# A reordered transformer stage with a three-pass output projection, and a pipelined last MLP stage

**Profile.** How to read it: one execution, slowest core, us unless ns; L and a number is a source line. 1 busy time by engine, 2 the same in 40 slices (tenths; PEclk the granted TensorE clock), 3 DMA queues, 4 the chain that set the end, 5 groups by cost and what they waited for, 6 DMA issues and landing times. The chain is left out here.

```text
span 5101.5 us, 160385 instructions
## 1 busy us (share of the span) xinstructions
PE 4206.7 (82%) x69250; PEld 2795.4 (55%) x69442; DVE 2997.8 (59%) x4429; ACT 2678.9 (53%) x4886; POOL 2320.4 (45%) x2090
## 2 busy tenths in 40 slices
PE   4868888888888888888888888888888884688866
PEld 2646666666666666666666666666666661222222
DVE  4446565666566666666656665666566554577624
ACT  4235555555555555555555555556555552466643
POOL 0245555555555555555555555555555541111000
PEclk6779999999999999999999999999999996699878
DMA  0022222222222222222222232222222221211000
GB/s 21 3 76 78 57 60 59 61 73 57 62 61 60 75 63 56 67 60 74 56 64 57 56 88 52 61 56 62 65 58 58 59 58 34 31 30 26 14 9 12
DMA packets 161947, 271.56 MB, mean 53 GB/s; under 512 B 40004, under 2 KB 49220, under 8 KB 159972
## 3 DMA queue, kind: packets, MB, share of 16 engines
q1 hardware_dynamic: 161256, 261.39, 20.3%
HBM read 23.96 MB, written 4.19 MB: 6 GB/s over the span
## 5 line engine op out<-in xcount | busy, mean ns | idle before, releaser
L1262 POOL TENSOR_TENSOR tr_qm<-tr_qm,tr_qn 128x1024 f32<-128x1024 f32 x384 | 912.7, 2377 | 816.1 <-DVE tr_qn L1536 816.1
L1651 ACT ACTIVATE tr_sqr<-ps 128x512 f32<-128x512 f32 x768 | 457.8, 596 | 1017.7 <-PE ps L1319 985.8
L1256 POOL TENSOR_TENSOR tr_qm<-tr_qm,tr_rn 128x1024 f32<-128x1024 f32 x384 | 722.7, 1903 | 15.0
L1553 DVE TENSOR_REDUCE tr_nmx<-ps 128x8 f32<-128x512 f32 x384 | 247.5, 686 | 699.8 <-PE ps L1361 678.1
L1533 DVE TENSOR_TENSOR tr_qm<-ps,tr_rope 128x512 f32<-128x512 f32 x768 | 527.3, 687 | 187.7 <-ACT tr_sqr L1651 180.2
L1319 PE MATMUL ps<-tr_whi,tr_xhi 128*128 128x512 f32 x1152 | 557.0, 484 | 48.1 <-POOL tr_wlo L1277 28.0
L1536 DVE TENSOR_TENSOR tr_qn<-ps,tr_rope 128x512 f32<-128x512 f32 x768 | 522.9, 681 | 0.0
L1421 PE MATMUL ps<-ident,tr_qm 128*128 128x128 f32 x3072 | 433.0, 281 | 71.3 <-ACT tr_kt L1695 58.4
L1319 PE MATMUL ps<-tr_wlo,tr_xhi 128*128 128x512 f32 x1152 | 470.4, 408 | 0.4 <-issue 0.3
L1319 PE MATMUL ps<-tr_whi,tr_xlo 128*128 128x512 f32 x1152 | 469.3, 407 | 0.0
L1544 DVE TENSOR_REDUCE tr_ss<-tr_sqr 128x16 f32<-128x1024 f32 x384 | 452.4, 1210 | 0.0
(11 more groups left out here) (216 smaller groups left out, 7411.0 us busy)
## 6 DMA issues: line engine op xcount, KB each, us to landing
tr_v<-tr_tv SPq DMA_DIRECT2D x1152, 128.0 KB
tr_v<-tr_tv SPq DMA_DIRECT2D x672, 64.0 KB
tr_wraw<-in_tr_wqkv SPq DMA_DIRECT2D x6, 1536.0 KB, 6.6
tr_xs<-xa SPq DMA_DIRECT2D x48, 128.0 KB, 2.6
tr_xf<-xa SPq DMA_DIRECT2D x48, 128.0 KB, 2.6
tr_xs<-xa SPq DMA_DIRECT2D x48, 127.8 KB, 3.6
tr_xf<-xa SPq DMA_DIRECT2D x48, 127.8 KB, 3.6
sm_qs<-sm_hi SPq DMA_DIRECT2D x64, 64.0 KB
```

The lines of the kernel that those rows point to most:

```text
L1256: nc.gpsimd.tensor_tensor(x, x, rn[:, n % 2, i, :].unsqueeze(2).broadcast_to([128, HEADS, DH]), ALU.mult).then_inc(scaled, 1)
L1262: nc.gpsimd.tensor_tensor(x, x, qn[:, 2 * i:2 * i + 2, :], ALU.add).then_inc(add_done, 1)
L1651: nc.scalar.activation(sqr[:, i, :], PK[i % 2], ACT.Square).then_inc(sq_done, 1)
```

**Old kernel.**

| what | us |
|---|---|
| time, median of 3 (lowest to highest) | 5069.25 (5062.0 to 5087.86) |
| the profiled execution: its time, its span | 5103.3, 5101.5 |
| busy over the span: TensorE, weight loads, VectorE, ScalarE, GpSimd | 4206.7, 2795.4, 2997.8, 2678.9, 2320.4 |
| from 1200 to 3000 us: score masks (one a tile), so one tile | 88 in 1800, 20.4 each |
| first hidden product of the last MLP on the chain that ended last | 4882.66 |

**Reference program.**

```python
xn = _layernorm(x)                                   # x: 8 sequences x 512 tokens x 128
x = x + retention(xn, ...) + transformer(xn, ...)    # L0
xn = _layernorm(x)
x = x + softmax_attention(xn, ...) + mlp(xn, ...)    # L1

def transformer(x):                                  # DEPTH = 6, 16 heads of 64, window 32
    for i in range(6):
        x = attn_layer(shift_tokens(x), Wqkv[i], q_scale[i], k_scale[i], Wo[i]) + x
        x = ffn_layer(shift_tokens(x), ln_g[i], ln_b[i], W1[i], b1[i], W2[i], b2[i]) + x
    return x

def attn_layer(x, Wqkv, qs, ksc, Wo):
    q, k, v = split(x @ Wqkv)            # per head: l2norm, scale, rotary tables on q and k
    out = local_attention(q, k, v)       # windows of 32, each with the window before it
    return out @ Wo                      # 1024 -> 128

def mlp(x, W_fc, ln_w, ln_b, W_proj):    # 128 -> 512 -> 128, weights cut to -1, 0, 1
    h = gelu(einsum('btd,hd->bth', x, absmean(W_fc)))
    return einsum('bth,dh->btd', layernorm(h, ln_w, ln_b), absmean(W_proj))
```

**Change tried.** Three things change. In the transformer the order of the steps is new on every engine, with the transposes of the result and the feed-forward steps later (result of t - 2, jobs one period later), the q and k transposes between the pieces of other products, and the load of the output weights through the buffer `wraw`. The output projection takes three passes over F32R halves: ScalarE writes the high half of the turned result, VectorE the low half from the same PSUM bank; GpSimd makes the low half of the weights. The last MLP is unrolled in periods that overlap up to four sequences, with F32R halves for the hidden product, pairs summed ahead of mean and variance, Ln and Exp in place of Sqrt and reciprocal, and the scaling behind the output product. (`pick` is now read with a broadcast.)

```diff
 turns, use = [], {}          # TensorE issues in the same order
 for t in range(FIRST_PERIOD, PERIODS):
...
     if is_tile(t):
         turns.append(("max", t))
+    if is_tile(t - 2):
+        turns += [("on", t - 2, 0), ("on", t - 2, 1)]
+    if job(t, 5) is not None:
+        turns.append(("out", job(t, 5)))
     if is_tile(t):
         turns += [("pt", t, 0), ("pt", t, 1)]
+    if is_tile(t + 1):
+        turns += [("qk", t + 1, 0), ("qk", t + 1, 1)]
+    if job(t, 4) is not None:
+        turns += [("gate", job(t, 4), 0), ("val", job(t, 4), 0)]
+    if is_tile(t + 1):
+        turns += [("qk", t + 1, 2), ("qk", t + 1, 3)]
...
-    if is_tile(t + 1):
-        turns += [("qk", t + 1, i) for i in range(4)]
...
     for a in range(PAIRS):                                          # output(h)
-        last = nc.tensor.matmul(bank(("wo", h))[:, 0:2 * TILE], wo[:, a, :], ot[:, a, :],
-                                start=(a == 0), stop=(a == PAIRS - 1))
+        for k, (wt, o) in enumerate(((wohi, othi), (wohi, otlo), (wolo, othi))):
+            last = nc.tensor.matmul(bank(("wo", h))[:, 0:2 * TILE], wt[:, a, :], o[:, a, :],
+                                    start=(a == 0 and k == 0), stop=(a == PAIRS - 1 and k == 2))
...
                 for t in range(FIRST_PERIOD, PERIODS):              # TensorE, transformer
...
+                    if is_tile(t - 2):
+                        turn_result(t - 2, 0)
+                        turn_result(t - 2, 1)
                     if is_tile(t):
                         shift(t)
...
+                    if is_tile(t - 1):
+                        weigh(t - 1)
                     if is_tile(t):
                         weights_across(t, 0)
                         weights_across(t, 1)
+                    if is_tile(t + 1):
+                        turn_qk(t + 1, 0)
+                        turn_qk(t + 1, 1)
+                    if job(t, 4) is not None:
+                        hidden(job(t, 4), 0)
                     if is_tile(t + 1):
                         project_v(t + 1, 0)
+                        turn_qk(t + 1, 2)
+                        turn_qk(t + 1, 3)
+                    if job(t, 4) is not None:
+                        hidden(job(t, 4), 1)
+                    if is_tile(t + 1):
                         project_v(t + 1, 1)
...
+                def low_result(n, f):                               # VectorE, behind rotate(t + 2, 1)
+                    dve.wait_ge(othi_ready, 2 * n + f + 1)
+                    o = (slice(None), slice(4 * f, 4 * f + 4), slice(n % 2 * TILE, (n % 2 + 1) * TILE))
+                    nc.vector.tensor_tensor(otlo[o], bank(("on", n, f)).rearrange("p (i t) -> p i t", t=TILE),
+                                            othi[o].bitcast(FP32), ALU.subtract).then_inc(ot_ready, 1)
...
+                for t in range(PERIODS):                            # TensorE, last MLP
+                    if t and is_seq(t):
+                        hidden(t)
+                    if is_seq(t - 1):
+                        mean(t - 1)
+                    if is_seq(t - 2):
+                        output(t - 2)
+                        variance(t - 2)
...
+                for t in range(PERIODS):                            # VectorE, last MLP
+                    if is_seq(t - 2):
+                        sum_squares(t - 2)
+                    if is_seq(t - 1):
+                        center(t - 1)
+                    if is_seq(t - 3):
+                        final(t - 3)
+                    if is_seq(t - 2):
+                        correction(t - 2)
...
+                for t in range(PERIODS):                            # ScalarE, last MLP
+                    if is_seq(t + 1):
+                        high(t + 1)
+                    if is_seq(t):
+                        gelu(t)
+                    if is_seq(t - 1):
+                        square(t - 1)
+                    if is_seq(t - 2):
+                        nc.scalar.preload_act_table_set("natural_log_exp_and_others")
+                        inverse(t - 2)
```

More of the change, by code:

```diff
@@ L1075, in half @@
         def half(t):
-            return (t - 1) // 2 if is_tile(t - 1) and t % 2 == 0 else None
+            return (t - 2) // 2 if is_tile(t - 2) and t % 2 == 1 else None
         def layer_of(n):
@@ L1151, in load_raw @@
                     if l:
-                        for i in range(3):
-                            sp.wait_ge(wlo_ready[i], l)
+                        sp.wait_ge(wolo_ready, l)
                     sp.dma_start(wraw[:, :], w["tr_wqkv"][l * 128:(l + 1) * 128, :]).then_inc(wraw_loaded, 16)
@@ L1162, in load_wo @@
                 def load_wo(l):
-                    if l:
-                        sp.wait_ge(xb_ready, 2 * SEQS * l)
-                    sp.dma_start(wo[:, :, :].rearrange("p a b -> p (a b)"),
+                    for i in range(3):
+                        sp.wait_ge(wlo_ready[i], l + 1)
+                    sp.dma_start(wraw[:, 0:INNER],
                                  w["tr_wo"][l * 128:(l + 1) * 128, :]).then_inc(wo_loaded, 16)
@@ L1219, in _ @@
                 for t in range(FIRST_PERIOD, PERIODS):
-                    if job(t, 1) is not None:
-                        shifted_xf(job(t, 1))
+                    if job(t, 2) is not None:
+                        shifted_xf(job(t, 2))
                     if (t + 5) % TPS == 0 and (t + 5) // TPS < NJ:
@@ L1224, in _ @@
                     l, rest = divmod(t, SEQS * TPS)
-                    if 0 < l < DEPTH and rest == 1:
+                    if 0 <= l < DEPTH and rest == 0:
                         load_wo(l)
-                    if 0 <= l < DEPTH and rest == 5:
+                    if 0 <= l < DEPTH and rest == 6:
                         if l:
@@ L1301, in _ @@
                         bound(t + 2)
-                    if job(t, 2) is not None:
-                        layer_norm(job(t, 2))
                     if (t + 4) % TPS == 0 and (t + 4) // TPS < NJ:
                         low_x((t + 4) // TPS)
+                    l, rest = divmod(t, SEQS * TPS)
+                    if 0 <= l < DEPTH and rest == 2:
+                        low_wo(l)
                     l, rest = divmod(t + 3, SEQS * TPS)
@@ L1482, in _ @@
                         project(t + 2, 3)
-                    if job(t, 1) is not None:
-                        mean(job(t, 1))
+                    if job(t, 5) is not None:
+                        mlp_output(job(t, 5))
+                    if is_tile(t - 1):
+                        weigh(t - 1)
                     if is_tile(t):
@@ L1487, in _ @@
                         weights_across(t, 1)
[L1488 to L1494, removed]
+                    if is_tile(t + 1):
+                        turn_qk(t + 1, 0)
+                        turn_qk(t + 1, 1)
+                    if job(t, 4) is not None:
+                        hidden(job(t, 4), 0)
                     if is_tile(t + 1):
                         project_v(t + 1, 0)
+                        turn_qk(t + 1, 2)
+                        turn_qk(t + 1, 3)
+                    if job(t, 4) is not None:
+                        hidden(job(t, 4), 1)
+                    if is_tile(t + 1):
                         project_v(t + 1, 1)
+                    if job(t, 4) is not None:
+                        hidden(job(t, 4), 2)
+                    if job(t, 2) is not None:
+                        mean(job(t, 2))
                     if job(t, 3) is not None:
[L1499 to L1502, removed]
+                        variance(job(t, 3))
                     if half(t) is not None:
@@ L1619, in _ @@
                         rotate(t + 2, 1)
-                    if job(t, 2) is not None:
-                        correction(job(t, 2))
+                    if is_tile(t - 2):
+                        low_result(t - 2, 0)
+                        low_result(t - 2, 1)
+                    if is_tile(t + 2):
+                        sum_squares(t + 2, 0)
+                        rotate(t + 2, 2)
+                        rotate(t + 2, 3)
+                    if job(t, 5) is not None:
+                        final(job(t, 5))
                     if is_tile(t - 1):
@@ L1624, in _ @@
                         normalize(t - 1, 1)
[L1625 to L1635, removed]
+                    if job(t, 4) is not None:
+                        gated(job(t, 4), 0)
                     if is_tile(t + 2):
                         sum_squares(t + 2, 1)
+                    if job(t, 4) is not None:
+                        gated(job(t, 4), 1)
                     if is_tile(t):
                         sum_weights(t)
+                    if job(t, 4) is not None:
+                        gated(job(t, 4), 2)
+                    if job(t, 2) is not None:
+                        center(job(t, 2))
                     if job(t, 3) is not None:
-                        gated(job(t, 3), 2)
+                        correction(job(t, 3))
```

(181 more changed lines are left out.)

182 lines of the change are left out of this document (69 added, 113 removed).

**Forecast.** The prediction took TensorE to set the pace in the layers. It summed 190 us (order), 40 us (output) and 100 us (last stage) to 330 us, so 4740 us, shaded to 4760 us; range 4640 to 4880 us.

**Effect.** Run time went down by 10.6%.

The changed kernel takes 4540.32 us (median of 4, 4534.78 to 4545.86) against 5078.56 us (4 runs, 5062.0 to 5093.38): ratio 0.8941, 95% interval 0.8906 to 0.8976, 538 us less. The profiled execution took 4535.64 us with a span of 4533.8 us, against 5103.3 us with a span of 5101.5 us.

A forecast was written before the change was run, and what follows sets the result against it.

The forecast's parts named there:

- Direction and bound: Whole kernel: TensorE sets the pace in the layers, busy 522.91 of 600 us; faster by over 0.5% at chance 0.92.
- The new order: Layers, 192 tiles: products between ScalarE's copies and a later result's turn take back 1.0 of 2.6 us a tile, 190 us.
- VectorE as the next limit: Layers: VectorE gains two passes of about 0.68 us a tile, nearing TensorE's time in tiles without MLP work.
- the prediction's own way to a slower kernel: Unhidden weight loads cost 85 us, VectorE's passes delay projections 1.0 us a tile, 190 us: 5245 us; slower at chance 0.05.
- The output in three passes: Output projection: 24 records of 256 columns take 2.9 to 3.6 us against 3.72; saves 10 to 80 us, taken as 40.
- A reading of the gaps: Layers: TensorE idles some 2.6 us a tile, 0.99 us before the mask product for the last tr_qt copy, 0.2 to 0.4 elsewhere.
- The last stage: Last MLP stage: overlapping sequences, eleven periods of about 11 us replace 219 us, about 100 us saved.

**Why the prediction was wrong.**

The forecast was 4760 us (4640 to 4880), from a sum that gave 330 us; the kernel took 4540 us, 538 us less than before.

- **Direction and bound: right.** TensorE sets the pace of the layers (busy 523 of 600 us before, 569 after), and the gaps ahead of its transposes and masks were the largest thing to win.
- **The new order: this term failed, in its size.** The prediction took back 1.0 us of 2.6 us of gaps a tile, 190 us, "and not all 2.6, since VectorE gains two passes ... and comes close to TensorE's time". The order gave 381 us, 2.0 us a tile: with the new last stage in both and the output in float32 in both, 4964.8 us in the old order and 4583.5 us in the new. TensorE's gaps over the 192 tiles fell by 297 us between these two, 1.5 us a tile, and its time lost at half clock by 48 us. This is the main cause of the measured outcome. A large part of it is the q and k transposes put between other products, so that ScalarE empties a bank while TensorE works on something else: putting them back together took 246 us from the changed kernel, and interleaving them alone in the kernel before gave 177 us. The rest goes by subtraction to the moving of mean, variance, the feed-forward steps and the result's turn; these were not tested one by one. Some 65 us of the gaps that went had no releaser in the profile, and why they went is open.
- **VectorE as the next limit: mostly wrong.** With its low-half passes doubled, 1.4 us a tile more, the kernel lost 61 us, 0.32 us a tile; the prediction's own way to a slower kernel had 1.0 us a tile for the two passes. In the changed kernel it idles about 4 us of the 17.9 us of a tile.
- **The clock: left out.** In the kernel before TensorE's clock fell to half 40 times in the layers, 37 of them shortly behind a gap of 1.2 us or more; (1 - clock) summed over them comes to 74 us, and to 11 us after. The prediction counted busy time as fixed work, while part of it was work at 1.2 GHz.
- **The output in three passes: right.** 40 us were forecast; with the output put back to one float32 product and the rest changed the kernel took 4583.5 us, 505 us below the kernel before, against 538 us with the three passes: 33 us, or 47 us between the two profiled executions. The 24 records start 0.12 us apart, the faster of the two paces that the prediction allowed, so they take 2.9 us for two tiles. The 3.72 us that it set against them hold the last record's way through the array; from start to start the 16 float32 records take 3.5 us, so the top of its 10 to 80 us was out of reach. VectorE's two added passes cost nothing that shows in TensorE's gaps: about 172 us over the layers without them, 174 us with them.
- **A reading of the gaps: a little off.** Of the 0.99 us of idle time ahead of the mask that the prediction names, about 0.2 us is a mask product that left no record, so the gaps before are about 0.13 us a tile smaller than they look (461 in place of 487 us over the layers). This explains none of the miss.
- **The last stage: right, a little low.** 100 us were forecast; alone it gave 124 us (4964.8 us against 5088.4). Its periods take 9.3 us, not 11. The starts of the output products, 4456.38 to 4502.91 us for five periods:

```profile
4456.38 3.60 PE L1978 MATMUL ps<-ml_g,ml_wp 128*128 128x512 f32 x8
4465.11 3.60 PE L1978 MATMUL ps<-ml_g,ml_wp 128*128 128x512 f32 x8
...
4502.91 3.60 PE L1978 MATMUL ps<-ml_g,ml_wp 128*128 128x512 f32 x8
```

**What to carry to other kernels.**

Where one engine is busy 87% and the rest of its time is many waits of 0.2 to 1 us for a bank that another engine empties, put independent products between the turns: here this alone gave 177 of 5085 us, and 381 us together with the other moves of the new order. Judge an added pass on a second engine by its idle time per period, and check it by doubling the pass, rather than discount the whole gain for it. Take what a group of products costs from start to start, not from the first start to the last end: here 3.72 us was 3.5 us of pace. Look at the granted clock in short stretches: a mean of 0.98 hid 40 falls to half speed, and all but 6 left with the gaps.

**What the runs showed of the hardware.**

- TensorE's clock fell from 2.4 to 1.2 GHz after a standstill of 1.3 us (none of its records from 2149 to 2150 us, clock 0.50 from 2152 to 2154 us) in a stretch in which it had been busy for most of the time before. The layers of the kernel before have 88 gaps of 1.2 us or more and 40 falls, so other gaps of like length went without a fall. What decides between them was not studied.
- F32R products (on the high and low halves) of 256 columns, each with its own weight load, started 0.12 us apart, half of the 0.23 to 0.24 us of 512 columns: a new 128x128 weight for every product cost nothing visible at this size, though a load is shown as 0.19 us.
- A product can be missing from every tile of a trace: the changed kernel's shows 384 mask products, all the others 192, while the weight loads are 384 in each. The time of the missing one then stands as idle time or under the product ahead of it.
